# A selective-scan block with FP4 feed-forward on eight cores: four short strips' B rows through selector matmuls, and the weight rounding moved from VectorE to GpSimd

## The chip, the cores and the metric

The kernel runs on all 8 cores of one Trainium2 chip. The metric is the device time of the slowest core in microseconds (us). Three timed runs of the kernel before gave 90.41 us in the median (89.83 to 90.49). TensorE is called PE, VectorE DVE, ScalarE ACT, GpSimd POOL and SyncE SP in the rows.

## The reference, cut to what matters

The input is four sequences of 512 tokens with 128 features. Two layers follow each other, each with a layer norm ahead of it and behind it and a residual:

```
x = x + layernorm(mamba_block(layernorm(x)))
x = x + layernorm(fp4_ffn(layernorm(x)))

mamba_block:  delta = softplus(dt @ dt_w + dt_b)
              h[t]  = exp(delta[t] * A[n]) * h[t-1] + delta[t] * u[t] * B[t, n]     for 16 states n
              y[t]  = sum over n of h[t, n] * C[t, n]
fp4_ffn:      every block of 16 values is divided by max|block| / 6, rounded to the grid
              0, 0.5, 1, 1.5, 2, 3, 4, 6, and multiplied by the scale again;
              this is done to the activations and to the weights w_gate, w_up and w_down
```

Two parts matter here: the product `delta * u * B` of each state, called dB, and the rounding of the three weight matrices. The rounding of a block is: divide (`wraw`), form |w| times 2^22, take the maximum of that and a floor, add the value, subtract the maximum again (which rounds), multiply by the scale.

## The kernel before, in words

Each core works on a window of 512 tokens (four tiles of 128) and writes two tiles of them, called j = 0 (tile 1) and j = 1 (tile 3). Channels lie on the partitions, in two halves (`dt` 0 and 1).

**The scan stage.** The state recursion runs along the time axis in DVE scans. The work is cut into 20 strips: strips 0 to 3 are states 0 to 3 over the first 256 tokens (short), strips 4 to 15 are states 4 to 15 over all 512 tokens (full), strips 16 to 19 are states 0 to 3 over the second 256 tokens (short). A strip has two steps, one for each half of the channels, so there are 40 steps. For each strip, ACT makes the decay `exp(delta*A)` into PSUM (L476, ring of three banks), somebody makes dB in SBUF (128x512 for a short strip, 128x1024 for a full one, ring of `HR` = 6), DVE scans (L935), PE transposes the states, ACT weighs them with C (L494, `hc`), PE adds them up by transposes into PSUM.

**Who makes dB.** The row B[n] is needed on all 128 partitions. For the first `OWN` = 2 strips PE spreads it with a matmul against a selector (`sel`, L654) and DVE multiplies out of PSUM (L909). For all others SP writes the B rows to DRAM (L277) and reads them back broadcast to all partitions (`Bbc`, L271), and POOL multiplies (L241). SP first reads rows 2 and 3 of the first half (`b_early`), then the full rows 4 to 15 with two in flight (`b_both`), then the second halves of rows 0 to 3.

**The order on each engine** is written out by hand: every engine walks through the same steps h = 0, 1, 2, ..., and the table `PLACE` says at which step a piece of other work stands. Entries from `yg` on are counted from the end of the tile's strips (32 for j = 0, 40 for j = 1). A semaphore wait in a piece holds up all that stands behind it on that engine.

**The weights.** POOL divides them (L341). ACT lifts each third (gate, up, down) into a PSUM bank (`wM`, steps 9, 13, 17, L505). DVE rounds it in two instructions with the floor's maximum inside them (steps 10, 14, 18, L942 and L943). POOL multiplies by the scales (`w_mult`, step 38, L369). At step 52 PE transposes all three, ACT copies the results to SBUF (L510, L514), and the gate matmul of j = 0 waits for all of it.

**The tail.** After the scans comes a chain of small steps for j = 0 and j = 1, interleaved: product with the gate (`yg`, L950), output projection, moments, 1/sqrt on POOL (`rs3`, L373), z1 (L973), moments, `rs4`, FP4 rounding of the activations on DVE (L1002, L1006, L1011), gate and up matmuls, FP4 rounding of the hidden values (L1028, L1032, L1036, L1041), `hqT` transposes, down matmul, moments, `rs5` (L400), output. PE issues unused transposes ahead of some pieces (`WARM`, `IDLE`). On POOL `rs3` of j = 0 stands at step 38, behind the last dB and behind `w_mult`.

Of the kernel before, what the change touches and what calls it, by code (L numbers as in the profile page):

```python
# [18 lines left out]
    cp=(1, 3), Ct=(2, 5), w_lift=(9, 13, 17), w_round=(10, 14, 18), w_mult=(38, 38, 38), wT=(52,), wTe=(52,), oT=(21,), oTe=(22,), oc=(22,), oce=(24,),  # L19
# [13 lines left out]
OWN = 2  # L33
# [11 lines left out]
def program(nc, x_d, head_d, mix_d, dtw_d, row_d, w_gate, w_up, w_down, out_d):  # L45
# [63 lines left out]
    with ctx:  # L109
# [36 lines left out]
        wt = sb("wt", [P, WW])  # L146
# [975 lines left out]
```

## Time and profile before

| | |
|---|---|
| median of three timed runs | 90.41 us (89.83 to 90.49) |
| the profiled execution's own time | 90.36 us |
| span of its slowest core (core 6) | 88.5 us; all cores 87.1 to 88.5 us |
| busy: PE, DVE, ACT, POOL | 64.2, 73.4, 56.5, 55.5 us |
| POOL dB products, L241 | 18 instructions, 35.2 us |
| DVE scans, L935 | 24 of 128x512, 8 + 8 of 128x256: 27.2, 4.9 and 5.3 us |
| weight rounding and scaling | DVE L942 x3 and L943 x3, POOL L369 x3 |

The span runs from the first to the last instruction of a core; 1.9 us of the profiled execution lie around it. A row of the timeline reads: start, duration, engine, line, operation, output<-inputs with shapes, how many instructions were merged, and in brackets how long the engine was idle before it and for whom. Merged instructions overlap a little at their ends, so the start-to-start distance, not the duration, is the pace of an engine that runs without a gap.

### The profile page before, as it was taken

The page shows a single profiled execution, that of the slowest core. Times are in us where ns is not written, and L with a number is a line of the kernel's source. Part 1 is how long each engine was busy: PE and PEld are TensorE (multiplying, and loading weights), DVE is VectorE, ACT ScalarE, POOL GpSimd, SP SyncE. Part 2 cuts the span into 40 slices and gives each one's busy share as a digit, 9 for nine tenths or more (in the row PEclk, how much of TensorE's full clock was granted, in tenths as well). Part 3 has the DMA queues.
Part 4 walks back from the last instruction along what each step waited for, and adds up shares of the span by engine and source line. Part 5 has one row for each costly group of instructions (what it writes and reads, how often), then busy time and mean ns, then how long its engine had stood idle before and what let it go on. Part 6 is the DMA issues. An engine that isn't in the chain of part 4 may idle for free.

```text
span 88.5 us, 1353 instructions; the slowest of 8 cores (87.1 to 88.5 us)
## 1 busy us (share of the span) xinstructions
PE 64.2 (73%) x377; PEld 50.1 (57%) x377; DVE 73.4 (83%) x158; ACT 56.5 (64%) x120; POOL 55.5 (63%) x65
## 2 busy tenths in 40 slices
PE   2977799991549165848989677769979579879830
PEld 2965694480324045727768666655759449559720
DVE  2465599897775999999999999999979888789841
ACT  1364764979959776988969999899781631512100
POOL 5079600447399999999999999995038582003120
PEclk9999999999855555555557999999999999999999
DMA  0764640007838657758840000000000000000000
GB/s 12 153 94 137 127 111 0 7 15 86 270 56 161 135 153 177 138 139 129 221 125 0 0 0 0 7 0 0 0 4 0 0 0 0 0 11 0 0 30 30
DMA packets 5372, 5.59 MB, mean 63 GB/s; under 512 B 650, under 2 KB 3828, under 8 KB 5364
## 3 DMA queue, kind: packets, MB, share of 16 engines
q1 hardware_dynamic: 4948, 5.35, 27.7%
q10 hardware_dynamic: 416, 0.16, 0.7%
q8 instruction: 3, 0.05, 0.3%
q14 instruction: 5, 0.04, 0.2%
HBM read 5.34 MB, written 0.16 MB: 62 GB/s over the span
## 4 chain that ended last, share of the span: by engine, by line
DVE 40%; issue 17%; POOL 13%; PE 12%; DMA 10%; ACT 4%; POOLq 1%; ACTq 1%; SPq 0%; DVEq 0%
DVE hs L935 23%; POOL dB L241 8%; DMA Bbc<-b_rows 6%; PE bank L552 5%; DMA head<-in_head 4%; PE bank L619 2%; PE bank L603 2%; POOL rs L377 2%; DVE st L915 1%; POOL rs L373 1%; DVE hhx L1028 1%; DVE mv L916 1%; DVE amax L1020 1%; ACT acc L427 1%; PE bank L610 1%
## 5 line engine op out<-in xcount | busy, mean ns | idle before, releaser
L241 POOL TENSOR_TENSOR dB<-du,Bbc 128x1024 f32<-128x1024 f32 (+1 forms) x18 | 35.2, 2004 | 1.9 <-DMA Bbc<-b_rows 1.9
L476 ACT ACTIVATE bank<-delta,negA 128x512 f32<-128x512 f32 (+1 forms) x40 | 23.9, 604 | 6.6 <-DVE hs L935 5.3
L935 DVE TENSOR_TENSOR_SCAN hs<-bank,dB 128x512 f32<-128x512 f32 x24 | 27.2, 1201 | 1.0 <-POOL dB L241 1.0
L552 PE MATMUL bank<-ident 128*128 128x128 f32 x134 | 19.3, 295 | 1.7 <-POOL ones L306 1.7
L552 PE MATMUL bank<-ident,hs 128*128 128x128 f32 x56 | 12.3, 348 | 9.4 <-DVE hs L935 9.4
L552 PEld LDWEIGHTS bank<-ident 128*128 128x128 f32 x134 | 17.1, 153 | 2.7 <-POOL ones L306 1.7
L552 PEld LDWEIGHTS bank<-ident,hs 128*128 128x128 f32 x56 | 7.8, 174 | 13.5 <-DVE hs L935 13.0
L552 PE MATMUL bank<-ident,hc 128*128 128x128 f32 x64 | 13.8, 342 | 0.3 <-ACT hc L494 0.2
L494 ACT ACTIVATE hc<-bank,Ct 128x256 f32<-128x256 f32 x31 | 13.1, 460 | 0.0
L552 PEld LDWEIGHTS bank<-ident,hc 128*128 128x128 f32 x64 | 9.7, 178 | 1.5 <-ACT hc L494 1.1
L341 POOL TENSOR_TENSOR wraw<-wraw,recip_w 128x384 f32<-128x384 f32 (+1 forms) x3 | 2.4, 820 | 6.4 <-DVE recip_w L878 6.4
L935 DVE TENSOR_TENSOR_SCAN hs_cut<-bank,dB 128x256 f32<-128x256 f32 x8 | 4.9, 675 | 1.6 <-POOL dB L241 1.1
L865 DVE SCALAR_TENSOR_TENSOR acc<-bank,head,acc 128x256 f32<-128x256 f32 (+3 forms) x12 | 4.8, 479 | 1.1 <-ACT acc L427 1.1
L935 DVE TENSOR_TENSOR_SCAN hs<-bank,hs_cut,dB 128x256 f32<-128x256 f32 x8 | 5.3, 730 | 0.0
L396 POOL TENSOR_SCALAR sc<-amax 128x22 f32<-128x22 f32 x2 | 0.7, 340 | 6.0 <-DVE amax L1020 6.0
L400 POOL TENSOR_TENSOR rs<-ve,halves 128x1 f32<-128x1 f32 x2 | 1.4, 676 | 4.9 <-DVE ve L1051 4.9
L373 POOL TENSOR_TENSOR rs<-ve,halves 128x1 f32<-128x1 f32 x2 | 1.1, 556 | 5.0 <-DVE ve L968 5.0
L552 PE MATMUL bank<-ident,hs_cut 128*128 128x128 f32 x8 | 2.5, 410 | 2.1 <-DVE hs_cut L935 1.9
L795 PE MATMUL bank<-wguT,hfT 128*128 128x352 f32 x8 | 2.9, 481 | 0.8 <-issue 0.4
L545 ACT ACTIVATE hqT<-bank 128x256 f32<-128x256 f32 x2 | 0.8, 384 | 3.8 <-PE bank L552 3.8
L552 PEld LDWEIGHTS bank<-ident,hs_cut 128*128 128x128 f32 x8 | 1.1, 188 | 3.3 <-DVE hs_cut L935 3.3
L603 PE MATMUL bank<-hT,head 128*128 128x256 f32 (+1 forms) x8 | 2.2, 403 | 0.7 <-ACT hT L442 0.3
(147 smaller groups left out, 109.4 us busy)
## 6 DMA issues: line engine op xcount, KB each, us to landing
Bbc<-b_rows SPq DMA_DIRECT2D x15, 256.0 KB, 4.3
head<-in_head SPq DMA_DIRECT2D x2, 128.0 KB, 2.5
wraw<-in_w_down SPq DMA_DIRECT2D x1, 176.0 KB, 3.6
xs<-in_x ACTq DMA_DIRECT2D x1, 128.0 KB, 2.9
xs<-in_x SPq DMA_DIRECT2D x1, 128.0 KB, 2.5
wraw<-in_w_gate SPq DMA_DIRECT2D x1, 128.0 KB, 2.4
wraw<-in_w_up SPq DMA_DIRECT2D x1, 128.0 KB, 2.7
outboth<-in_mix SPq DMA_DIRECT2D x1, 128.0 KB, 3.8
```

Of the source, the lines that this page charges most:

```text
L241: return engine.tensor_tensor(dB[:, i % HR, :, cols], du[:, :, cols], row, ALU.mult)
L341: nc.gpsimd.tensor_tensor(blocks(wraw[:, PART[s]]), blocks(wraw[:, PART[s]]), spread(recip_w[:, PBLK[s]]), ALU.mult).then_inc(S["wx_ready" ...
L373: nc.gpsimd.tensor_tensor(rs345[:, j, 0, 0:1], ve345[:, j, 0, 0:1], halves[:, 2:3], ALU.pow).then_inc(S["rs3"], 1)
L377: nc.gpsimd.tensor_tensor(rs345[:, j, 1, 1:2], ve345[:, j, 1, 1:2], halves[:, 3:4], ALU.pow).then_inc(S["least4"], 1)
L476: nc.scalar.activation(bank[DECAY[h % 3]][:, cols], delta[:, dt, cols], ACT.Exp, scale=negA[:, dt, state:state + 1]).then_inc(S["dA_ready" ...
L494: last = nc.scalar.activation(hc[:, k % HC, j], bank[TURNED[k % 2]][:, j * DI:(j + 1) * DI], ACT.Copy, scale=Ct[:, j, state:state + 1])
L552: return nc.tensor.matmul(out, src, ident[0:m, 0:m], start=start, stop=stop, is_transpose=True)
L603: nc.tensor.matmul(bank[BANK["xin", c, dt]][:, 0:(c + 1) * W - first], inw[:, dt * P:(dt + 1) * P], hT[:, first:(c + 1) * W], start=True, ...
L619: last = nc.tensor.matmul(bank[BANK["xp", c]][0:NX, 0:W], xpw[:, dt], u[:, dt, chunk(c)], start=(dt == 0), stop=(dt == DT - 1))
L795: nc.tensor.matmul(bank[n][:, 0:F], hfT[:, j], wguT[:, m, :], start=True, stop=True).then_inc(S[f"{piece}_ready"], 1)
L865: nc.vector.scalar_tensor_tensor(into, bank[BANK["xin", c, dt]][:, begin:begin + W - skip], taps[:, dt, HALO - lag:TAPS - lag], into, ALU. ...
L935: nc.vector.tensor_tensor_scan(states(i, dt, cols), bank[DECAY[h % 3]][:, cols], dB[:, i % HR, dt, cols], first, ALU.mult, ALU.add).then_i ...
```

## The change

1. `OWN` goes from 2 to 4: PE now spreads B for all four short first strips, and DVE makes their dB. Two spread rows share a PSUM bank, and DVE waits for all four matmuls before the first product. The early broadcast of rows 2 and 3 (`b_early`) is gone; SP waits for both DRAM writes and then reads the full rows at once.
2. The rounding of the weights leaves DVE. ACT lifts into a new SBUF tile `wlift` at the same steps 9, 13, 17. POOL does the rest in four instructions a third: maximum, add, subtract, multiply, with a wait on its own semaphore after each of the first three.
3. Gate and up (s = 0, 1) are done at step 38, ahead of `rs3` of j = 0. The down third is split: maximum and add at step 64, subtract and multiply at step 72. PE transposes gate and up at step 52 and down at step 72; ACT copies down at step 69. The down matmul of j = 0, and not the gate matmul, waits for the down third.

```diff
-    cp=(1, 3), Ct=(2, 5), w_lift=(9, 13, 17), w_round=(10, 14, 18), w_mult=(38, 38, 38), wT=(52,), wTe=(52,), oT=(21,), oTe=(22,), oc=(22,), oce=(24,),
+    cp=(1, 3), Ct=(2, 5), w_lift=(9, 13, 17), w_round=(38, 38), w_half=(64,), w_rest=(72,), wT=(52, 72), wTe=(52, 69), oT=(21,), oTe=(22,), oc=(22,), oce=(24,),
-OWN = 2
+OWN = 4
...
             for c in range(C):
                 sp.wait_ge(dtB[c], 1)
                 sp.dma_start(b_rows[:, chunk(c)], xdbl[0:NS, chunk(c)]).then_inc(b_out[c], 16)
-            sp.wait_ge(b_out[0], 16)
-            for q in range(OWN // BR, SPLIT // BR):
-                spread_rows(q * BR, BR, chunk(0), b_early[q])
-            sp.wait_ge(b_out[1], 16)
+            for c in range(C):
+                sp.wait_ge(b_out[c], 16)
...
+            def half_rounded(s):
+                pool.wait_ge(S["wM_ready"], s + 1)
+                link(nc.gpsimd.tensor_scalar(wlift[:, PART[s]], wlift[:, PART[s]], FLOOR, None, ALU.max))
+                link(nc.gpsimd.tensor_tensor(wt[:, PART[s]], wraw[:, PART[s]], wlift[:, PART[s]], ALU.add))
+
+            def rounded(s):
+                link(nc.gpsimd.tensor_tensor(wt[:, PART[s]], wt[:, PART[s]], wlift[:, PART[s]], ALU.subtract))
+                nc.gpsimd.tensor_tensor(blocks(wt[:, PART[s]]), blocks(wt[:, PART[s]]), spread(sc_w[:, PBLK[s]]),
+                                        ALU.mult).then_inc(S["wq_ready"], 1)
...
-                for s in due(h, "w_mult"):
-                    pool.wait_ge(S["wr_ready"], s + 1)
-                    nc.gpsimd.tensor_tensor(blocks(wt[:, PART[s]]), blocks(wt[:, PART[s]]), spread(sc_w[:, PBLK[s]]),
-                                            ALU.mult).then_inc(S["wq_ready"], 1)
+                for s in due(h, "w_round"):
+                    half_rounded(s)
+                    rounded(s)
+                for _ in due(h, "w_half"):
+                    half_rounded(2)
+                for _ in due(h, "w_rest"):
+                    rounded(2)
...
-                    nc.scalar.activation(bank[BANK["wM", s]][:, 0:PART[s].stop - PART[s].start], wraw[:, PART[s]], ACT.Abs,
-                                         scale=MAGIC).then_inc(S["wM_ready"], 1)
+                    nc.scalar.activation(wlift[:, PART[s]], wraw[:, PART[s]], ACT.Abs, scale=MAGIC).then_inc(S["wM_ready"], 1)
...
             for n in range(OWN):
-                nc.tensor.matmul(bank[BANK["bB", n]][:, 0:W], sel[:, n], xdbl[0:NS, chunk(0)], start=True,
+                nc.tensor.matmul(bank[BANK["bB", n]][:, chunk(n // 2)], sel[:, n], xdbl[0:NS, chunk(0)], start=True,
...
             for i in range(OWN):
-                dve.wait_ge(S["bB_ready"], i + 1)
+                dve.wait_ge(S["bB_ready"], OWN)
...
-                for s in due(h, "w_round"):
-                    dve.wait_ge(S["wM_ready"], s + 1)
-                    lifted = bank[BANK["wM", s]][:, 0:PART[s].stop - PART[s].start]
-                    link(nc.vector.scalar_tensor_tensor(wt[:, PART[s]], lifted, FLOOR, wraw[:, PART[s]], ALU.max, ALU.add))
-                    nc.vector.scalar_tensor_tensor(wt[:, PART[s]], lifted, FLOOR, wt[:, PART[s]], ALU.max,
-                                                   ALU.subtract, reverse1=True).then_inc(S["wr_ready"], 1)
```

On POOL, from the dB products to the 1/sqrt of j = 0 (`rs`), before:

```order
L341 TENSOR_TENSOR wraw<-wraw,recip_w 128x352
L241 TENSOR_TENSOR dB<-du,Bbc 128x2x256 x2
L241 TENSOR_TENSOR dB<-du,Bbc 128x1024 x12
L241 TENSOR_TENSOR dB<-du,Bbc 128x2x256 x4
L369 TENSOR_TENSOR wt<-wt,sc_w 128x384 x2
L369 TENSOR_TENSOR wt<-wt,sc_w 128x352
L373 TENSOR_TENSOR rs<-ve,halves 128x1
```

The same place now:

```order
L338 TENSOR_TENSOR wraw<-wraw,recip_w 128x352
L240 TENSOR_TENSOR dB<-du,Bbc 128x1024 x12
L240 TENSOR_TENSOR dB<-du,Bbc 128x2x256 x4
L343 TENSOR_SCALAR wlift<-wlift 128x384
L344 TENSOR_TENSOR wt<-wraw,wlift 128x384
L347 TENSOR_TENSOR wt<-wt,wlift 128x384
L348 TENSOR_TENSOR wt<-wt,sc_w 128x384
L343 TENSOR_SCALAR wlift<-wlift 128x384
L344 TENSOR_TENSOR wt<-wraw,wlift 128x384
L347 TENSOR_TENSOR wt<-wt,wlift 128x384
L348 TENSOR_TENSOR wt<-wt,sc_w 128x384
L382 TENSOR_TENSOR rs<-ve,halves 128x1
```

Two short products are gone ahead of the full ones, and eight instructions stand where three stood, ahead of the first `rs`.

On POOL, from the activation scale of j = 1 (`sc`, 128x8) to the end of the hidden scales (`sc`, 128x22), now:

```order
L401 TENSOR_SCALAR sc<-amax,rs 128x8
L343 TENSOR_SCALAR wlift<-wlift 128x352
L344 TENSOR_TENSOR wt<-wraw,wlift 128x352
L405 TENSOR_SCALAR sc<-amax 128x22
L347 TENSOR_TENSOR wt<-wt,wlift 128x352
L348 TENSOR_TENSOR wt<-wt,sc_w 128x352
L405 TENSOR_SCALAR sc<-amax 128x22
```

Before, the two 128x22 scales followed the 128x8 one with nothing between them; now two instructions of the down third stand before the first and two behind it.

On PE, from the gate and up matmuls of j = 1 to the transposes of the hidden values of j = 0 (`hht`), now:

```order
L802 MATMUL bank<-wguT,hfT 128x352 x2
L559 MATMUL bank<-ident,wt 128x128 x2
L559 MATMUL bank<-ident,wt 96x128
L559 MATMUL bank<-ident 128x128 x8
L559 MATMUL bank<-ident,hht 128x128 x2
```

The three transposes of the down third (`wt`) stood before the 18 warm transposes of step 54; they now stand between the up matmul of j = 1 and the 8 warm transposes.

## Rows read from the trace of the kernel before

**Rows 1.** The page, its first line.
```profile
span 88.5 us, 1353 instructions; the slowest of 8 cores (87.1 to 88.5 us)
```

**Rows 2.** Timeline of POOL: start, us, instruction, merged count, [idle before <- releaser].
```profile
23.45 1.27 POOL L241 TENSOR_TENSOR dB<-du,Bbc 128x512 f32<-128x512 f32 x1 [1.86 <-DMA Bbc<-b_rows]
...
25.90 2.36 POOL L241 TENSOR_TENSOR dB<-du,Bbc 128x1024 f32<-128x1024 f32 x1
...
53.66 2.52 POOL L241 TENSOR_TENSOR dB<-du,Bbc 128x512 f32<-128x512 f32 x2
...
58.59 2.40 POOL L369 TENSOR_TENSOR wt<-wt,sc_w 128x384 f32<-128x384 f32 x3
65.50 0.55 POOL L373 TENSOR_TENSOR rs<-ve,halves 128x1 f32<-128x1 f32 x1 [4.52 <-DVE ve L968]
```

**Rows 3.** Timeline of DVE, the scan stage.
```profile
24.82 2.49 DVE L935 TENSOR_TENSOR_SCAN hs_cut<-bank,dB 128x256 f32<-128x256 f32 x4 [1.06 <-POOL dB L241]
28.36 3.53 DVE L935 TENSOR_TENSOR_SCAN hs<-bank,dB 128x512 f32<-128x512 f32 x3 [1.04 <-POOL dB L241]
31.80 0.53 DVE L942 SCALAR_TENSOR_TENSOR wt<-bank,wraw 128x384 f32<-128x384 f32 x1
...
32.85 4.55 DVE L935 TENSOR_TENSOR_SCAN hs<-bank,dB 128x512 f32<-128x512 f32 x4
...
58.31 2.65 DVE L935 TENSOR_TENSOR_SCAN hs<-bank,hs_cut,dB 128x256 f32<-128x256 f32 x4
...
65.35 0.42 DVE L950 TENSOR_TENSOR yg<-bank,zs 128x256 f32<-128x256 f32 x1
```

**Rows 4.** Timeline of DVE, its own dB products.
```profile
19.50 1.28 DVE L909 TENSOR_TENSOR dB<-du,bank 128x512 f32<-128x512 f32 x2
```

**Rows 5.** Timeline of SP, broadcast reads; then landing times, by the tile.
```profile
19.16 1.84 SPq L271 DMA_DIRECT2D Bbc<-b_rows  x2
24.02 0.98 SPq L271 DMA_DIRECT2D Bbc<-b_rows  x2
...
DMA to landing us min/median/max: 3.2/4.3/5.2
```

**Rows 6.** POOL instructions by line (ns min/median/max), and one of the timeline.
```profile
L341 POOL TENSOR_TENSOR wraw<-wraw,recip_w x3: 783/838/839, 16.8 to 20.8; 128x384 f32<-128x384 f32 x2, 128x352 f32<-128x352 f32 x1
L336 POOL TENSOR_SCALAR diagD<-ident,head x2: 368/368/369, 9.7 to 10.0; 128x128 f32<-128x128 f32 x2
L386 POOL TENSOR_SCALAR x<-z,shift x2: 615/616/616, 66.6 to 70.8; 128x128 f32<-128x128 f32 x2
72.91 0.35 POOL L392 TENSOR_SCALAR sc<-amax,rs 128x8 f32<-128x8 f32 x1 [0.17 <-POOL rs L379]
```

**Rows 7.** One line of DVE (ns min/median/max); then timelines of DVE and POOL.
```profile
L876 DVE TENSOR_SCALAR recip_w<-amax_w x2: 188/494/801, 15.9 to 17.6; 128x48 f32<-128x48 f32 x1, 128x22 f32<-128x22 f32 x1
17.62 0.80 DVE L876 TENSOR_SCALAR recip_w<-amax_w 128x22 f32<-128x22 f32 x1
17.56 0.84 POOL L341 TENSOR_TENSOR wraw<-wraw,recip_w 128x384 f32<-128x384 f32 x1
81.17 0.52 DVE L1032 SCALAR_TENSOR_TENSOR hht<-gth,hhx 128x352 f32<-128x352 f32 x1
81.31 0.81 POOL L400 TENSOR_TENSOR rs<-ve,halves 128x1 f32<-128x1 f32 x1 [1.40 <-DVE ve L1051]
```

**Rows 8.** Timeline of the tail, DVE and PE.
```profile
73.43 0.29 DVE L1002 SCALAR_TENSOR_TENSOR ht<-hlift,hx 128x128 f32<-128x128 f32 x1 [0.38 <-ACT hlift L531]
75.43 0.53 DVE L1028 TENSOR_TENSOR hhx<-hh,recip 128x352 f32<-128x352 f32 x1
77.02 1.04 PE L552 MATMUL bank<-ident 128*128 128x128 f32 x8
78.22 0.55 PE L552 MATMUL bank<-ident,hht 128*128 128x128 f32 x3 [0.16 <-DVE hht L1041]
```

**Rows 9.** PE's timeline; then windows: us, PE busy (x), granted clock, DMA share, GB/s.
```profile
67.76 2.13 PE L552 MATMUL bank<-ident 128*128 128x128 f32 x18
70.86 0.33 PE L552 MATMUL bank<-ident,ht 128*128 128x128 f32 x1 [0.97 <-DVE ht L1011]
72.86 2.35 PE L552 MATMUL bank<-ident 128*128 128x128 f32 x20
...
21.00:22.00 1.00, 0.16 (x1) 1.00 1.17 130
...
23.00:24.00 1.00, 0.28 (x2) 0.82 1.00 385
```

More of the change, by code:

```diff
@@ L145, in program @@
         wraw = sb("wraw", [P, WW])
-        wt = sb("wt", [P, WW])
+        wt, wlift = sb("wt", [P, WW]), sb("wlift", [P, WW])
         amax_w, recip_w, sc_w = sb("amax_w", [P, WB]), sb("recip_w", [P, WB]), sb("sc_w", [P, WB])
@@ L194, in program @@
                  "delta_ready du_ready du_late z_ready zs_ready h0_ready dA_ready dB_pool scan_done "
-                 "hT2_ready hc_ready hc_used wx_scaled wx_ready wM_ready wr_ready wq_ready hfM_ready hhM_ready wT_ready wT_read "
+                 "hT2_ready hc_ready hc_used wx_scaled wx_ready wM_ready wq_ready hfM_ready hhM_ready wT_ready wT_read "
                  "yg_ready oT_ready oTe_ready oc_ready outsr_ready ot_ready sr_ready y2s_ready y3_ready r_ready "
@@ L203, in program @@
         b_out = [sem(f"b_out{c}") for c in range(C)]
-        b_early = [sem(f"b_early{q}") for q in range(SPLIT // BR)]
         b_late = [sem(f"b_late{q}") for q in range(SPLIT // BR)]
@@ L361, in _ @@
                     else:
-                        pool.wait_ge((b_late if a > 0 else b_early)[state // BR], 16)
+                        pool.wait_ge(b_late[state // BR], 16)
                     if i >= HR:
@@ L501, in _ @@
                     act.wait_ge(S["wx_ready"], s + 1)
-                    act.wait_ge(S["cp_ready"], C)
-                    if s > 0:
-                        act.wait_ge(S["wr_ready"], s)
-                    nc.scalar.activation(bank[BANK["wM", s]][:, 0:PART[s].stop - PART[s].start], wraw[:, PART[s]], ACT.Abs,
-                                         scale=MAGIC).then_inc(S["wM_ready"], 1)
-                for _ in due(h, "wTe"):
-                    for s in range(2):
-                        act.wait_ge(S["wT_ready"], s + 1)
-                        nc.scalar.activation(wguT[:, s, :], bank[BANK[f"w{s}", 0]][:, 0:F],
-                                             ACT.Copy).then_inc(S["wT_read"], 1)
-                    act.wait_ge(S["wT_ready"], 3)
-                    for i, (f, m) in enumerate(FT):
-                        nc.scalar.activation(wdT[0:m, i, :], bank[BANK["w2", 0]][0:m, i * DM:(i + 1) * DM],
-                                             ACT.Copy).then_inc(S["wT_read"], 1)
+                    nc.scalar.activation(wlift[:, PART[s]], wraw[:, PART[s]], ACT.Abs, scale=MAGIC).then_inc(S["wM_ready"], 1)
+                for down in due(h, "wTe"):
+                    if not down:
+                        for s in range(2):
+                            act.wait_ge(S["wT_ready"], s + 1)
+                            nc.scalar.activation(wguT[:, s, :], bank[BANK[f"w{s}", 0]][:, 0:F],
+                                                 ACT.Copy).then_inc(S["wT_read"], 1)
+                    else:
+                        act.wait_ge(S["wT_ready"], 3)
+                        for i, (f, m) in enumerate(FT):
+                            nc.scalar.activation(wdT[0:m, i, :], bank[BANK["w2", 0]][0:m, i * DM:(i + 1) * DM],
+                                                 ACT.Copy).then_inc(S["wT_read"], 1)
                 for _ in due(h, "oTe"):
@@ L710, in _ @@
                     freed[n] = (S["C_ready"], j + 1)
-                for _ in due(h, "wT"):
-                    pe.wait_ge(S["wq_ready"], 3)
-                    for s in range(3):
+                for down in due(h, "wT"):
+                    for s in ((2,) if down else (0, 1)):
+                        pe.wait_ge(S["wq_ready"], s + 1)
                         n = BANK[f"w{s}", 0]
@@ L729, in _ @@
                     pe.wait_ge(S["outw_in"], 16)
-                    pe.wait_ge(S["wr_ready"], 3)
+                    pe.wait_ge(S["C_ready"], C)
                     claim(n)
@@ L791, in _ @@
                         if j == 0:
-                            pe.wait_ge(S["wT_read"], 2 + NF)
+                            pe.wait_ge(S["wT_read"], m + 1)
                         pe.wait_ge(S["hfT_ready"], j + 1)
@@ L814, in _ @@
                     n = BANK["down", j]
+                    if j == 0:
+                        pe.wait_ge(S["wT_read"], 2 + NF)
                     pe.wait_ge(S["hqT_act"], j + 1)
```

2 lines of the change are left out of this document (1 added, 1 removed), and 4 rows, old and new, of the table BANK.

## The prediction

> **What bounds the kernel now.** I read the page first, for the span [rows 1] and the busy tenths: POOL and DVE are both full from about 24 to 58 us. Then the chain of waits, which in that stretch changes back and forth between DVE scans and POOL products: neither engine alone sets the pace, both do. So I read the two timelines. POOL starts its first product at 23.45, when a broadcast read lands, and then has no gap until its last multiply of the weights at 58.59 + 2.40 = 60.99 [rows 2]. A full product takes (53.66 - 25.90) / 12 = 2.31 us from start to start, a short one (58.59 - 53.66) / 4 = 1.23 us. Behind that POOL is idle for 4.52 us, until DVE has the variance that its 1/sqrt (rs3 of j = 0, at 65.50) needs. DVE has two gaps of 1.06 and 1.04 us, each ended by a product, then none from 28.36 to its last scans [rows 3]. Rounding one weight third costs it 32.85 - 31.80 = 1.05 us.
>
> So ahead of 65.5 us the scans on DVE set the end, with 4.5 us of slack on POOL. Behind it comes a tail of small dependent steps, mostly DVE, which begins with rs3 of j = 0 and lasts 88.5 - 65.5 = 23.0 us.
>
> **DVE's side of the change.** Removed: three roundings, 3 x 1.05 = 3.15 us less what the shorter third saves, about 3.1. Added: two products of 0.64 [rows 4], and a wait for four spreading matmuls instead of one (two more, about 0.4 us, an estimate from the 0.37 us of one matmul record). First product at 19.9, four of them to 22.45, eight short scans at 2.49 / 4 = 0.62 [rows 3] to 27.4, where the first full scan starts instead of at 28.36. The gain is 1.0 + 3.1 = 4.1 us: strip 16 is scanned from 54.2 instead of 58.31, and the variance for rs3 of j = 0 would be there at 65.4 - 4.1 = 61.3. ACT's lifts stand at the same steps and cost nothing as long as the decays stay ahead. More PE work at 19 us lies beside DVE's products.
>
> **POOL's side.** Its first product waits for full row 4. Before, two short rows landed first, the full row at 24.02 [rows 5], where SP goes on to its next read. Without the early read in the way I take 0.6 us less, 23.4; the bounds are 19.16 + 3.2 = 22.4 and 24.0. Two short products of 1.23 are gone, so the last product ends at 23.4 + 12 x 2.31 + 4 x 1.23 = 56.1.
>
> Now come eight instructions instead of three. Add and subtract read two whole tensors as the products do: one of 512 columns takes 1.27, one of 1024 takes 2.36 [rows 2], which is 0.18 fixed plus 2.13 ns a column, so 1.00 us for 384. The multiply with a spread scale is 0.84 (L341) [rows 6]. The maximum has one tensor input and no row of its own: by L336 (0.368 for 128 columns) it is 0.18 + 3 x 0.19 = 0.75, by L386 (0.616) 0.18 + 3 x 0.44 = 1.49; I take 0.8, nearer to L336, since L386 ran beside DVE moments and may hold a wait. Each of three waits on its own result leaves 0.17 us (the idle ahead of L392) [rows 6]. A third is 0.8 + 1.0 + 1.0 + 0.84 + 0.5 = 4.15 us, the bounds are 3.55 (add and subtract at 0.84, gaps at 0.1) and 4.85. Two thirds take 8.3 us (7.1 to 9.7) and end at **64.4** (63.2 to 65.8).
>
> rs3 of j = 0 stands behind them. So POOL, not DVE, now sets its time: 64.4 instead of 65.50. Of DVE's 4.1 us, **1.1 us** are left; DVE waits 3 us in front of z1 of j = 0, and everything behind it in its order waits too.
>
> The one-input maximum is where a page speaks. The Trainium skill, GPSIMD Engine Reference, section Engine selection, says that one-input operations on GpSimd run at about line rate, while two-input ones are about twice as slow as VectorE's. By it the maximum would be nearer 0.5 us than 0.8, as an estimate, and the forecast 0.6 us lower.
>
> **The tail.** The down third's four instructions come in the middle of it. They are short of slack in two ways.
>
> First, DVE instructions. A DVE instruction on SBUF did not run beside a POOL one: L876 on 22 columns took 0.80 us where its other instance on 48 took 0.19; it started 0.06 us behind a POOL multiply and ended 0.02 us behind it [rows 7]. The other way round, L400 on POOL took 0.81 us when it started under L1032, with both its inputs in SBUF. Before, POOL's tail instructions are tiny. Now the maximum (0.75 for 352 columns) starts at about 72.1, behind the scale of j = 1, and holds up L1002 of j = 1, due at 73.43 - 1.1 = 72.3, by 0.4 us; the add (0.93) holds up L1006 by 0.5; the subtract holds up L1028, due at 75.43 - 1.1 + 0.9 = 75.2 [rows 8], by about 0.65; the multiply L1032 by 0.1. Together **1.6 us**, bounds 0 and 2.1. All these stand on DVE's dense chain.
>
> The Trainium skill, SBUF — State Buffer, section Who interferes with whom, says the same more strictly: a VectorE instruction with two SBUF inputs and a GpSimd one that reads SBUF share one port pair, and the later one is blocked until the other is done. By it the four waits sum to 2.1 us, and the result would be 0.5 us higher.
>
> Second, PE's down transposes wait for POOL's last multiply, at about 77.3, and the 8 warm transposes (1.04 us) come behind them, so the hidden transposes could start at 78.7. With the 1.6 us above, DVE has their input at 78.22 - 1.1 + 1.6 = 78.7: this wait is covered by the other. Without the blocks it would cost 0.6 us on its own.
>
> **Sum.** -1.1 + 1.6 = +0.5 us on the profiled execution's 90.36: **90.9 us**. That execution lies 0.05 us under the median. About 1% is what a measurement of this kernel can tell from no change, so I call under 89.5 faster and over 91.3 slower. The forecast is no change, with its own range of 90.1 to 91.7.
>
> **Rivals.**
>
> *The clock falls in the tail (slower).* PE's warm transposes of step 54 follow the transposes of the up weights, which POOL now delivers at 64.4, so they end near 67.2 (18 take 2.13); the next matmul (hfqT of j = 0) comes at 70.86 - 1.1 = 69.8. PE is idle for 2.6 us, where it was idle for 0.97 [rows 9], and before that another 1.5 us, waiting for the weights. At 21 to 24 us, with a similar lull (0.16 of a microsecond busy, later 0.28), the granted clock went from full (2.4 GHz) to half (1.2 GHz) [rows 9]. Half the clock would stretch the 20 warm transposes (2.35 us) and the gate and up matmuls before them, and PE's slack there is under 1 us; I price it at 1.2 us, between 0.3 and 2.4: 92.1. It decides once the clock falls before 70 us on a core that is not ahead of the others. Against it: the tail is dense on both sides of the lull.
>
> *POOL's prices are high (slower).* With 4.85 us a third, rs3 comes at 65.8, and the down third costs 0.4 more: 90.36 + 0.3 + 2.0 = 92.7.
>
> *The blocks do not bite (faster, little).* Only L876 showed a held-up DVE instruction, and it has a single tensor input. If those with two pass, 0.6 us for PE's wait is left: 90.36 - 1.1 + 0.6 = 89.9.
>
> *POOL's block is cheap and the row lands early (faster).* With 3.55 us a third and 0.7 us less for the landing, rs3 is at 62.5: 90.36 - 3.0 + 1.6 = 89.0. POOL decides as long as its block ends behind 61.3, where DVE would.
>
> *The change does not unload DVE.* The order of the instructions shows that it does.
>
> **Chances.** Forecast 0.38, clock 0.22, high prices 0.08, no blocks 0.15, cheap block 0.17. From the spread of each: faster 0.24 (cheap block 0.14, no blocks 0.07, forecast 0.03), same 0.39, slower 0.37 (clock 0.20, prices 0.07, forecast 0.10). The range that leaves out 2 in 10 is 89.0 to 92.5.
>
> **What would show it.** POOL: first product at 22.4 to 24.0, last dB end near 56.1, the eight instructions 8.3 us, no idle before rs3 of j = 0. DVE: no gap in the scans from 20 to 59 us, an idle of about 3 us before z1 of j = 0 with POOL as its releaser. Tail: the instructions that are L1002, L1006 and L1028 in the kernel before longer than 0.29, 0.29 and 0.53 us. PE: granted clock 1.0 or less at 67 to 75 us. The prediction is wrong if rs3 of j = 0 is ready before its variance, if the two-input DVE instructions keep their durations under POOL's, or if the tail behind rs3 is not near 23.0 + 1.6 us long.

## The result and the profile after

| | before | after |
|---|---|---|
| median (fastest to slowest), four runs each | 90.45 us (89.83 to 90.57) | 92.44 us (91.97 to 93.54) |
| profiled execution, its own time | 90.36 us | 91.97 us |
| spans of its cores | 87.1 to 88.5 us | 87.3 to 90.1 us |

The ratio of after to before is 1.0214, with a 95% interval of 1.0148 to 1.028: 1.9 us slower. Some executions of every kernel are slower as a whole; all ratios leave them out, the medians do not. The profiled execution is 1.6 us slower. The page of after, first lines and the clock of PE (tenths of 2.4 GHz in 40 slices of 2.25 us):

```profile
span 90.1 us, 1363 instructions; the slowest of 8 cores (87.3 to 90.1 us)
...
PEclk9999999995555555799999999999999759999995
...
L240 POOL TENSOR_TENSOR dB<-du,Bbc 128x1024 f32<-128x1024 f32 (+1 forms) x16 | 32.8, 2086 | 3.0 <-DMA Bbc<-b_rows 3.0
```

The drop to 7 and 5 in slices 32 and 33 (70 to 74 us) is new. Three stretches of a core add up to its span, so they are compared first: up to the start of POOL's first dB product (**start**), from there to `rs3` of j = 0 (**A**), and from there to the end (**tail**). In us, by core:

| core | 0 | 1 | 2 | 3 | 4 | 5 | 6 | 7 |
|---|---|---|---|---|---|---|---|---|
| before: start | 22.9 | 23.0 | 23.0 | 23.2 | 22.4 | 22.1 | 23.5 | 22.5 |
| before: A | 42.1 | 42.0 | 42.0 | 42.1 | 42.0 | 42.0 | 42.0 | 42.1 |
| before: tail | 22.9 | 23.0 | 23.0 | 22.9 | 23.0 | 23.0 | 23.0 | 23.0 |
| after: start | 23.5 | 23.7 | 23.2 | 22.4 | 23.0 | 21.9 | 22.9 | 23.4 |
| after: A | 42.0 | 41.6 | 41.2 | 41.3 | 41.2 | 41.2 | 41.2 | 41.3 |
| after: tail | 24.2 | 24.8 | 24.2 | 25.9 | 24.2 | 24.2 | 24.6 | 24.2 |

From core 6 before to core 1 after, the slowest of each, that is +0.2 - 0.4 + 1.8 = +1.6 us. Five cores have the same tail of 24.2; three have more.

**Stretch A.** Timeline of POOL on core 1 of after, in the columns of [rows 2]:

```profile
23.66 4.67 POOL L240 TENSOR_TENSOR dB<-du,Bbc 128x1024 f32<-128x1024 f32 x2 [2.61 <-DMA Bbc<-b_rows]
28.69 28.17 POOL L240 TENSOR_TENSOR dB<-du,Bbc 128x1024 f32<-128x1024 f32 x14 [0.36 <-DMA Bbc<-b_rows]
...
61.07 1.20 POOL L343 TENSOR_SCALAR wlift<-wlift 128x384 f32<-128x384 f32 x1
62.35 1.00 POOL L344 TENSOR_TENSOR wt<-wraw,wlift 128x384 f32<-128x384 f32 x1
63.42 0.99 POOL L347 TENSOR_TENSOR wt<-wt,wlift 128x384 f32<-128x384 f32 x1
64.49 0.84 POOL L348 TENSOR_TENSOR wt<-wt,sc_w 128x384 f32<-128x384 f32 x1
65.29 0.57 POOL L382 TENSOR_TENSOR rs<-ve,halves 128x1 f32<-128x1 f32 x1
```

The last row has no bracket: the 4.52 us that POOL waited there before [rows 2] are gone, and POOL is full up to its 1/sqrt. DVE now waits for it instead (same core):

```profile
61.82 0.15 DVE L969 TENSOR_SCALAR ve<-mv 128x1 f32<-128x1 f32 x1
65.89 0.38 DVE L974 SCALAR_TENSOR_TENSOR z<-res,rs,xs 128x128 f32<-128x128 f32 x1 [3.57 <-POOL rs L382]
```

The 0.36 us in the second POOL row is a wait for a later broadcast row. Before, POOL waited for a row once on every core; now it waits twice on cores 0 and 1, the only two with A above 41.3.

**Tail, on an ordinary core.** Timelines of POOL and DVE on core 0 of after:

```profile
73.20 1.09 POOL L343 TENSOR_SCALAR wlift<-wlift 128x352 f32<-128x352 f32 x1
73.41 0.42 DVE L1003 SCALAR_TENSOR_TENSOR ht<-hlift,hx 128x128 f32<-128x128 f32 x1 [0.38 <-ACT hlift L538]
74.18 0.28 DVE L1007 SCALAR_TENSOR_TENSOR ht<-hlift,ht 128x128 f32<-128x128 f32 x1
74.38 0.94 POOL L344 TENSOR_TENSOR wt<-wraw,wlift 128x352 f32<-128x352 f32 x1
74.81 0.65 DVE L1012 TENSOR_TENSOR ht<-ht,sc 128x128 f32<-128x128 f32 x1
75.81 0.93 POOL L347 TENSOR_TENSOR wt<-wt,wlift 128x352 f32<-128x352 f32 x1
75.91 1.21 DVE L1029 TENSOR_TENSOR hhx<-hh,recip 128x352 f32<-128x352 f32 x1
```

L1012 is L1011 in the kernel before (its core 6):

```profile
74.70 0.28 DVE L1011 TENSOR_TENSOR ht<-ht,sc 128x128 f32<-128x128 f32 x1
```

L1003 took 0.13 us more than in [rows 8], L1029 0.68 more, and L1012 0.37 more than this row. Together that is 1.18 us, the 24.2 - 23.0 of this core.

**Tail, where the clock falls.** Windows of 2 us. The fields are the busy time of PE, of its weight loads, of DVE, ACT and POOL, each with its number of instructions, then granted clock, DMA share and GB/s; core 0, then core 3 of after:

```profile
64.00:66.00 2.00, 0.84 (x5) 0.50 (x4) 0.00 (x0) 0.00 (x0) 1.92 (x3) 0.50 0.00 0
66.00:68.00 2.00, 2.00 (x12) 2.00 (x11) 1.76 (x8) 0.00 (x0) 1.51 (x5) 0.50 0.00 0
68.00:70.00 2.00, 2.00 (x11) 1.85 (x9) 1.86 (x10) 1.01 (x3) 1.33 (x3) 0.50 0.00 0
70.00:72.00 2.00, 0.99 (x5) 0.48 (x4) 1.70 (x9) 0.28 (x1) 1.44 (x4) 0.93 0.00 0
...
66.00:68.00 2.00, 0.30 (x3) 0.06 (x1) 1.87 (x10) 0.80 (x3) 1.33 (x4) 1.00 0.00 0
68.00:70.00 2.00, 0.49 (x2) 0.23 (x2) 1.73 (x8) 0.49 (x2) 1.44 (x4) 0.70 0.00 0
70.00:72.00 2.00, 2.00 (x4) 1.25 (x5) 1.04 (x5) 0.47 (x2) 1.83 (x4) 0.50 0.00 0
72.00:74.00 2.00, 2.00 (x10) 1.64 (x9) 1.52 (x4) 0.20 (x1) 1.47 (x2) 0.50 0.00 0
```

A granted clock of 1.00 is 2.4 GHz, 0.50 is 1.2 GHz. Before, it was 1.00 on all eight cores from 60 to 76 us; now it falls on all eight. On cores 0, 2, 4, 5 and 7 it falls about where PE waits for the up weights and lies over the unused transposes, which have time to spare: no cost. On cores 1 and 3 it falls after them, and on core 6 a second time after them; there it lies over the gate and up matmuls of j = 0, on which ACT and DVE wait. PE on core 1:

```profile
65.39 0.52 PE L559 MATMUL bank<-ident,wt 128*128 128x128 f32 x3 [1.54 <-POOL wt L348]
65.75 2.13 PE L559 MATMUL bank<-ident 128*128 128x128 f32 x18
70.66 0.33 PE L559 MATMUL bank<-ident,ht 128*128 128x128 f32 x1 [2.79 <-DVE ht L1012]
71.40 2.69 PE L802 MATMUL bank<-wguT,hfT 128*128 128x352 f32 x4 [0.41 <-issue]
```

The four gate and up matmuls took 2.69 us, where those of j = 1 took 1.45 at full clock. By their tails, against 24.2, core 1 lost 0.6 us, core 6 0.4 and core 3 1.7. Why the clock falls at one place on one core and at another on the next stays open.

### The profile page after: what moved, and what is told of

It is laid out like the page before. It is cut to its first block, busy times and chain, and to the rows that moved or that the text cites. A ratio compares the mean times of both kernels' runs of the same rounds, so it can differ in the third digit from the quotient of the medians.

```text
span 90.1 us, 1363 instructions; the slowest of 8 cores (87.3 to 90.1 us)
## 1 busy us (share of the span) xinstructions
PE 65.1 (72%) x381; PEld 50.0 (55%) x381; DVE 73.9 (82%) x156; ACT 55.9 (62%) x120; POOL 62.8 (70%) x72
## 3 DMA queue, kind: packets, MB, share of 16 engines
q1 hardware_dynamic: 4676, 5.08, 22.5%
## 4 chain that ended last, share of the span: by engine, by line
DMA 30%; POOL 19%; PE 17%; issue 14%; DVE 12%; ACT 2%; SPq 1%; POOLq 1%; DVEq 0%
DMA Bbc<-b_rows 29%; PE bank L559 7%; POOL dB L240 6%; PE bank L802 3%; POOL wlift L343 3%; POOL wt L347 2%; POOL wt L344 2%; PE bank L626 2%; PE bank L610 2%; DVE hhx L1029 2%; POOL wt L348 2%; DMA b_rows<-xdbl 2%; POOL rs L382 1%; SPq L270 1%; DVE amax L1021 1%
## 5 line engine op out<-in xcount | busy, mean ns | idle before, releaser
L240 POOL TENSOR_TENSOR dB<-du,Bbc 128x1024 f32<-128x1024 f32 (+1 forms) x16 | 32.8, 2086 | 3.0 <-DMA Bbc<-b_rows 3.0
L485 ACT ACTIVATE bank<-delta,negA 128x512 f32<-128x512 f32 (+1 forms) x40 | 23.7, 604 | 2.8 <-DVE hs L944 2.3
L559 PE MATMUL bank<-ident,hs 128*128 128x128 f32 x56 | 11.5, 328 | 8.2 <-DVE hs L944 8.2
L559 PE MATMUL bank<-ident,hc 128*128 128x128 f32 x64 | 12.6, 317 | 0.4 <-ACT hc L503 0.4
L559 PEld LDWEIGHTS bank<-ident,hc 128*128 128x128 f32 x64 | 8.6, 164 | 1.8 <-ACT hc L503 1.4
L409 POOL TENSOR_TENSOR rs<-ve,halves 128x1 f32<-128x1 f32 x2 | 1.4, 687 | 4.9 <-DVE ve L1052 4.9
L802 PE MATMUL bank<-wguT,hfT 128*128 128x352 f32 x8 | 4.1, 656 | 0.8 <-issue 0.4
L538 ACT ACTIVATE hlift<-hx 128x128 f32<-128x128 f32 x2 | 0.6, 306 | 5.4 <-DVE hx L999 5.4
L974 DVE SCALAR_TENSOR_TENSOR z<-res,rs,xs 128x128 f32<-128x128 f32 x2 | 0.8, 375 | 3.7 <-POOL rs L382 3.7
L343 POOL TENSOR_SCALAR wlift<-wlift 128x384 f32<-128x384 f32 (+1 forms) x3 | 3.5, 1154 | 0.0
L544 ACT ACTIVATE hfT<-bank 128x128 f32<-128x128 f32 x2 | 0.6, 278 | 4.4 <-PE bank L559 4.4
```

The lines of the kernel that those rows point to most:

```text
L240: return engine.tensor_tensor(dB[:, i % HR, :, cols], du[:, :, cols], row, ALU.mult)
L343: link(nc.gpsimd.tensor_scalar(wlift[:, PART[s]], wlift[:, PART[s]], FLOOR, None, ALU.max))
L485: nc.scalar.activation(bank[DECAY[h % 3]][:, cols], delta[:, dt, cols], ACT.Exp, scale=negA[:, dt, state:state + 1]).then_inc(S["dA_ready" ...
L559: return nc.tensor.matmul(out, src, ident[0:m, 0:m], start=start, stop=stop, is_transpose=True)
L802: nc.tensor.matmul(bank[n][:, 0:F], hfT[:, j], wguT[:, m, :], start=True, stop=True).then_inc(S[f"{piece}_ready"], 1)
```

## The experiments

### The two halves of the change, each alone

The first kernel has the four strips on DVE (`OWN = 4`, no early read) and rounds the weights as before. The second rounds on POOL and leaves the strips.

```diff
-OWN = 4
+OWN = 2
...
-            for c in range(C):
-                sp.wait_ge(b_out[c], 16)
+            sp.wait_ge(b_out[0], 16)
+            for q in range(OWN // BR, SPLIT // BR):
+                spread_rows(q * BR, BR, chunk(0), b_early[q])
+            sp.wait_ge(b_out[1], 16)
```

(That is the second against the change. The first is the kernel before with the opposite edit.)

> One half of the change alone: four short strips' B from the selector, DVE's products, no early broadcast; the weights are rounded on VectorE as before. Theory (the loss comes from the rounding on GpSimd): the scans start about 1.0 us earlier, three roundings of 1.05 us stay on DVE, POOL has slack, rs3 of j = 0 moves 1.0 us forward, the tail keeps its 23.0 us: ratio to before 0.989 (0.983 to 0.995). Rival (the first full row is what is late, and POOL sets the pace from it on): POOL's last multiply ends before 59 us anyway, so it would need a landing 4 us later to lose anything; ratio 1.00 or more would speak for it.

Measured: 90.99 us (90.04 to 91.66) against 90.54 for before. The tail was 23.0 on all cores, A 40.3 to 42.2. But on core 0 POOL started its first product at 25.6, the others at 21.9 to 23.4. That core issued its write of the B rows at 18.2 us, the others at 14.5 to 15.6: it was late before the spreading, the products and the reads that this half changes. The four runs gave no ratio, so the same kernel was run again with more of them:

> The four strips on VectorE alone, weights rounded on DVE as before, once more with more rounds. DVE's gain of 4.1 us cannot show as a whole, because DVE still rounds and POOL's first product still waits for the full row. Theory: tail 23.0 on all cores, A 40.3 to 42.2, first product spread over 22 to 25.6, time 90.2 us, ratio 0.99 to 1.00. Rival (the late first row in one core was chance, and the half alone gains): 88.8, ratio 0.98.

Measured: 90.13 us (88.97 to 91.54, 12 runs) against 90.56; ratio 0.9915 (0.9876 to 0.9955). This half alone is a gain, the small one of the theory, though here too two cores issued the write late (16.9 and 17.2 us). DVE on core 1 shows what it is made of:

```profile
19.52 2.48 DVE L906 TENSOR_TENSOR dB<-du,bank 128x512 f32<-128x512 f32 x4 [0.47 <-PE bank L651]
21.91 4.75 DVE L932 TENSOR_TENSOR_SCAN hs_cut<-bank,dB 128x256 f32<-128x256 f32 x8
26.58 3.44 DVE L932 TENSOR_TENSOR_SCAN hs<-bank,dB 128x512 f32<-128x512 f32 x3
```

Products, short scans and full scans follow without a gap; the two gaps of [rows 3], 1.06 and 1.04 us, are gone. DVE alone sets `rs3` here: on all 16 cores of the two traces `rs3` comes 44.1 us behind DVE's first product, wherever POOL's first product stands (45.4 to 46.3 us before). So a later landing (first products from 21.6 to 25.6) costs nothing in this kernel, and what makes a core slow is a late start of DVE's products.

That start has a new wait in it. DVE began 4.1 us behind the issue of the B write on every core before. With four spreading matmuls to wait for it begins at 4.5 us, and on 6 of these 16 cores at 4.7 to 5.5. PE on core 1 of `own4_again`, which belongs to the rows above; then PE and DVE on its core 7:

```profile
18.17 1.24 PE L651 MATMUL bank<-xdbl,sel 16*128 16x256 f32 x5
...
18.11 2.06 PE L651 MATMUL bank<-xdbl,sel 16*128 16x256 f32 x5
20.28 2.48 DVE L906 TENSOR_TENSOR dB<-du,bank 128x512 f32<-128x512 f32 x4 [1.29 <-PE bank L651]
```

On core 1 the granted clock was still 1.00 until 21 us; on core 7 it was 0.69 between 18 and 19 us and 0.50 behind that, and the same matmuls took 2.06 us.

> The other half alone: two strips from the selector and the early broadcast as before, the weights rounded on GpSimd with the down third apart. Theory: POOL's products end at 58.6 as before, the eight instructions now measured at 4.23 us a third end at 67.1, rs3 of j = 0 is 1.6 us later than before, the tail is 1.3 us longer by held-up VectorE instructions and 0 to 1.7 by the clock: ratio 1.032 to 1.050. Rival (the two halves are independent and each costs half of the measured 2%): ratio near 1.01.

Measured: 94.25 us (93.53 to 94.93), ratio 1.0428 (1.0376 to 1.048). A was 43.7 on all cores, the tail 24.2 to 24.9. POOL on core 2:

```profile
23.38 35.27 POOL L241 TENSOR_TENSOR dB<-du,Bbc 128x512 f32<-128x512 f32 x18 [1.31 <-DMA Bbc<-b_rows]
58.57 1.24 POOL L346 TENSOR_SCALAR wlift<-wlift 128x384 f32<-128x384 f32 x1
```

The 18 products take 35.27 us where 16 take 32.8, so everything behind comes 2.5 us later: 43.7 - 41.2. The halves don't add (-0.9% and +4.3%, together +2.1%): with the rounding on POOL, POOL sets `rs3`, and there the two products that the other half takes from it count in full. The loss is all in the rounding.

### The clock

Ten unused transposes between gate's and up's, and 20 more ahead of the transposes of the activations (`hfqT` of j = 0), all in time in which PE waits:

```diff
-WARM = {("hfqT", 1): 20, ("hqT", 1): 28, ("hfqT", 0): 18, ("hqT", 0): 8}
+WARM = {("hfqT", 1): 20, ("hqT", 1): 28, ("hfqT", 0): 38, ("hqT", 0): 8}
...
+                        if s == 1:
+                            warm(Y[1], 10)
```

> The changed kernel with 30 more unused transposes on TensorE in the tail: 10 between the gate and the up transposes of the weights (they fill the wait for POOL's last multiply) and 20 behind them. Theory (the lull lowers the clock, and on the cores where it is low during the gate and up matmuls of j = 0 the tail is 0.6 to 1.7 us longer): granted clock 1.0 from 60 us on, tail of the slowest core 24.2 instead of 24.8 to 25.9, ratio to before 1.004 to 1.014, against 1.021 of the changed kernel. Rival (the slowest core is slow for the late rs3 alone): ratio unchanged at 1.02.

Measured: the tail was 24.2 us on all eight cores, the three that were slowed in the change included. The window that showed 0.50 on core 3 of after, on the same core of this run:

```profile
70.00:72.00 2.00, 2.00 (x17) 1.74 (x16) 1.55 (x6) 0.78 (x2) 1.80 (x3) 1.00 0.00 0
```

So the clock's part of the tail, 0 to 1.7 us by core, is caused by PE's lull, and transposes whose result nobody uses take it away. The time was 92.64 us (91.26 to 93.11; ratio 1.0139, 1.0051 to 1.0228), which by itself shows no gain: the first products of the profiled execution began at 22.0 to 25.7, three cores behind 24. The latest again issued its write of the B rows late, at 18.5 us. On core 5 the clock still fell, from 64 to 70 us, at no cost.

### The down third's rounding out of the tail

Its maximum, add and subtract are left out, and its multiply stands ahead of POOL's first product. Nothing of it is left in the tail.

```diff
+            pool.wait_ge(S["wx_ready"], 3)
+            nc.gpsimd.tensor_tensor(blocks(wt[:, PART[2]]), blocks(wraw[:, PART[2]]), spread(sc_w[:, PBLK[2]]),
+                                    ALU.mult).then_inc(S["wq_ready"], 1)
...
-                for _ in due(h, "w_half"):
-                    half_rounded(2)
-                for _ in due(h, "w_rest"):
-                    rounded(2)
```

> The changed kernel without the down third's maximum, add and subtract (left out: that third is not rounded), its multiply moved into POOL's idle time before the first row lands. Theory (POOL's long instructions in the tail hold up VectorE): L1003/L1007 and L1029 back at 0.29 and 0.53 us, tail 1.3 us shorter, ratio 1.004 to 1.010; the clock may still fall. Rival (they only fill waits that are there anyway, as for the ACT lift): tail shorter by 0.3 us at most, ratio above 1.017.

Measured: 93.53 us (91.88 to 95.11), ratio 1.0217 (1.0119 to 1.0315): in the time, nothing came back. The trace shows two reasons. In this execution the first products began at 23.6 to 24.5 and A was 41.3 to 42.8, by later rows; the slowest core has 24.5 + 42.2 + 24.7. (The same edit in the next run began at 22.1 to 23.8.) And only cores 3, 5 and 7 have a tail of 23.0; the others have 24.4 to 24.7. DVE on core 3, then the windows of core 3 and of core 6:

```profile
74.87 0.28 DVE L1011 TENSOR_TENSOR ht<-ht,sc 128x128 f32<-128x128 f32 x1
75.60 0.52 DVE L1028 TENSOR_TENSOR hhx<-hh,recip 128x352 f32<-128x352 f32 x1
...
72.00:74.00 2.00, 2.00 (x13) 1.53 (x13) 1.42 (x6) 0.78 (x2) 1.26 (x3) 1.00 0.00 0
...
72.00:74.00 2.00, 2.00 (x10) 1.70 (x9) 1.55 (x7) 0.77 (x2) 0.81 (x2) 0.63 0.00 0
74.00:76.00 2.00, 2.00 (x12) 2.00 (x11) 1.61 (x6) 0.00 (x0) 0.37 (x1) 0.51 0.00 0
```

The held-up DVE instructions are back at 0.28 and 0.52 us, worth 1.2 us where the clock holds; where it falls over the gate and up matmuls, it takes 1.4 to 1.7 us itself. One cost had been removed and the other had grown, from three cores to five. If that is so, both edits together must bring the tail to 23.0 everywhere:

> The change with both edits at once: the added warm transposes of the clock test, and the down third's maximum, add and subtract left out with its multiply ahead of the first row. Theory (two separate costs in the tail, 1.2 us of POOL blocks on every core and 0 to 1.7 us of clock on some): the granted clock is 1.00 from 60 to 76 us on all cores or nearly all, the tail behind rs3 of j = 0 is 23.0 us on all of them, A stays near 41.2, and the time is about 1.2 us under the run with the warm transposes alone on the same first-row landing, 91.3 us. Rival (one cost only, in which blocks and clock replace each other): tails of 23.6 to 24.2.

Measured: tail 23.0 on all eight cores, A 41.2 to 41.4 (42.0 on the one core that waited for a row twice), 90.85 us (90.31 to 91.61, 10 runs), ratio 1.0062 (1.0022 to 1.0102). The rival with one shared cost is excluded: the two add. (The clock still fell on core 2, at 62 to 66 us, at no cost.) By the two ratios they are 1.5% of the 2.1%, give or take some 0.8% by their intervals.

### POOL as the bound of stretch A

Gate's and up's maximum, add and subtract are left out; the two multiplies and the down third stay.

```diff
-                    half_rounded(s)
-                    rounded(s)
+                    nc.gpsimd.tensor_tensor(blocks(wt[:, PART[s]]), blocks(wraw[:, PART[s]]), spread(sc_w[:, PBLK[s]]),
+                                            ALU.mult).then_inc(S["wq_ready"], 1)
```

> The changed kernel with the maximum, add and subtract of gate and up left out (these two thirds are not rounded, only multiplied at step 38). In the runs so far the span of each core is the start of POOL's first product, plus the time from it to rs3 of j = 0 (42.0 before, 41.2 changed, 43.7 with the rounding alone), plus the tail behind it. Theory (rs3 is late because it stands behind POOL's eight instructions): without six of them POOL ends 33.3 + 1.7 = 35 us after its first product, DVE needs 37.2 to 38.5, so rs3 comes 37.2 to 38.5 after the first product and follows DVE's variance; the tail stays at 24.2 (plus the clock). Rival (DVE's scans are what holds it, POOL's block only hides behind them): 41 again.

Measured, a single execution: 89.05 us against 90.74 (90.33 to 91.62) for before. A fell from 41.2 to between 37.5 and 38.5, and POOL on core 2 waits again:

```profile
56.33 1.65 POOL L374 TENSOR_TENSOR wt<-wraw,sc_w 128x384 f32<-128x384 f32 x2
61.66 0.55 POOL L382 TENSOR_TENSOR rs<-ve,halves 128x1 f32<-128x1 f32 x1 [3.69 <-DVE ve L969]
```

So POOL's six instructions of 6.8 us set `rs3` in the change. Without them DVE does, 2.7 to 3.7 us earlier behind the first product. That is the gain the change makes on DVE and cannot cash in.

### Less of the rounding on POOL, and the row in halves

POOL idles for some 6 us before `rs3` in the kernel with only the strips moved, and for 1 to 2 us before its first product. The hybrid uses that: the strips on DVE; of the weights only the gate third on POOL, its maximum and add ahead of the first product, its subtract behind the last; up and down rounded on DVE as before, nothing in the tail.

```diff
+            pool.wait_ge(S["wM_ready"], 1)
+            link(nc.gpsimd.tensor_scalar(wlift[:, :], wlift[:, :], FLOOR, None, ALU.max))
+            link(nc.gpsimd.tensor_tensor(wt[:, PART[0]], wraw[:, PART[0]], wlift[:, :], ALU.add))
...
+                    if s == 0:
+                        link(nc.gpsimd.tensor_tensor(wt[:, PART[0]], wt[:, PART[0]], wlift[:, :], ALU.subtract))
+                    else:
+                        pool.wait_ge(S["wr_ready"], s)
```

> The B half of the change, with the rounding shared: for the gate third ACT lifts ahead of its first decay, POOL takes the maximum and adds in its idle time before the first full row lands (2.3 us), and subtracts and multiplies at step 38; VectorE rounds up and down at steps 14 and 18 as before. Theory: POOL ends 36.3 us after its first product and is not what rs3 waits for; DVE has one rounding less, 1.05 us: from the first product to rs3 40.1 instead of 41.1, tail 23.0, no clock change, ratio 0.980 to 0.995 with the landing's spread. Rival (POOL's 2.3 us do not fit ahead of the landing, or the lift holds up the first decays): first product later by up to 1.3 us, no gain over the B half alone.

Measured: **88.9 us** (87.96 to 89.43) against 90.74, ratio 0.9711 (0.9621 to 0.9801): it beats both kernels. A was 39.1 to 39.7, the tail 23.0 on all cores, the clock 1.00 from 60 us on. POOL on core 0:

```profile
21.37 1.20 POOL L350 TENSOR_SCALAR wlift<-wlift 128x384 f32<-128x384 f32 x1
22.65 0.99 POOL L351 TENSOR_TENSOR wt<-wraw,wlift 128x384 f32<-128x384 f32 x1
23.88 4.67 POOL L241 TENSOR_TENSOR dB<-du,Bbc 128x1024 f32<-128x1024 f32 x2 [0.23 <-DMA Bbc<-b_rows]
...
63.53 0.57 POOL L376 TENSOR_TENSOR rs<-ve,halves 128x1 f32<-128x1 f32 x1 [1.89 <-DVE ve L973]
```

The maximum and add fill the wait for the row (0.23 us are left of it), and POOL has 1.89 us of slack before the 1/sqrt. DVE sets `rs3`: on six cores it comes 43.1 us behind DVE's first product instead of 44.1, which is the one rounding saved (1.05 us [rows 3]). On cores 0 and 1 DVE also waited 0.5 and 0.8 us for a product whose row was late.

Last, the wait for the first full rows: rows 4 and 5 are read in two halves of the tokens, the first as soon as its half is written, and POOL multiplies them in halves. Once on the kernel with the strips alone, once on the hybrid.

```diff
+                spread_rows(SPLIT, BR, chunk(c), b_half[c])
+            for n in range(SPLIT + BR, NS):
```

> The B half of the change alone, but rows 4 and 5 are read in two halves of the time axis: the first halves right behind the first write to DRAM, as the dropped early read was, and POOL makes the first two full strips in four products of half the width. Theory (with the early read gone, POOL's first product waits for a read that is issued 1.3 us later, and the slowest of eight cores takes the latest landing, 25.6 us in the B half alone): first product at 21.2 to 23.5 on all cores, from it to rs3 41.0 to 42.0, tail 23.0, ratio 0.975 to 0.99. Rival (the landing is late by load on the memory, whatever is read first): first products again up to 25 us, ratio about 1.00.

> Both of the above: shared rounding and the first two full rows read and multiplied by halves. Theory: first product at 23.3 at the earliest (POOL's maximum and add end there), rs3 40.0 to 40.5 us behind it, tail 23.0: ratio 0.965 to 0.985. Rival as for each: with the row landing at 22.4 or so, the 2.3 us of rounding push the first product back, and the gain is that of one of the two alone (0.98 to 0.99).

Measured: 89.96 us (89.13 to 90.16; ratio 0.9883, 0.9798 to 0.9969) and 89.52 us (88.56 to 90.04; 0.9824, 0.9735 to 0.9913). The first product came at 21.7 to 22.8 in the former, but A grew to 41.2 to 43.3: `rs3` again came 44.1 us behind DVE's first product on all eight cores, so an earlier start of POOL bought nothing there. In the hybrid POOL's first product cannot start before its maximum and add end, and came at 23.3 to 24.5. The halves did not help (its interval overlaps that of the hybrid, and its median is higher).

## Why the prediction came out as it did

The median of 92.44 fell in the range (89.0 to 92.5), by 0.06 us: that is luck. "Slower" had a chance of 0.37, next to 0.39 for "same". The likeliest case, 90.9 with its own 90.1 to 91.7, did not happen; the time is that of the clock rival (92.1), reached in part by other terms. By its steps:

- **POOL sets `rs3` and DVE waits about 3 us: right.** 3.57 us, and the run without gate's and up's rounding shows it by removal. DVE's variance would have come at 61.3 by the forecast; 61.97 on core 1, where one DVE instruction of the chain (L964) took 0.96 us, against 0.35 on core 3, beside POOL's maximum and add.
- **A third costs 4.15 us: right in the sum** (61.07 - 56.84 = 4.23, both starts of L343), from two misses that cancel. The maximum took 1.18 to 1.20 us, not 0.8; it should have been taken nearer to L386 than to L336 [rows 6]. The wait on an own result left 0.07 to 0.09 us, not 0.17. The Trainium skill, GPSIMD Engine Reference, section Engine selection, puts one-input operations at about line rate; this trace does not agree, as the maximum with one tensor input took longer (1.20) than the add with two (1.00).
- **The first product at 23.4, 0.6 us less than with the early read: wrong.** It came at 21.9 to 23.7 by core, and the slowest core is the one with the latest: 23.66 against 23.45. In addition two cores waited for a later row, and their A is 0.4 and 0.7 us longer. No term stood for that. The steps gave `rs3` 1.1 us earlier; on six cores A did shrink by 0.8, but on the slowest core `rs3` came only 0.2 earlier (65.29 against 65.50). The wait for four spreading matmuls was right at full clock (0.43 us against 0.4), and hidden behind POOL here; the lower clock that lengthens it in other runs has no term.
- **Blocks of 1.6 us: mechanism right, size 0.4 too high.** The tail was 1.2 us longer on cores without a clock cost, and 23.0 again without the down third. The forecast had the maximum hold up L1002 by 0.4; it cost 0.13. The add held up the third of the small instructions (L1012 in the kernel after) for 0.37, not the second (that was so on cores 1 and 3 only). The subtract did what was said (0.68 against 0.65), and the multiply cost nothing. By the Trainium skill, SBUF — State Buffer, section Who interferes with whom, a VectorE instruction with two SBUF inputs contends with a GpSimd one that reads SBUF, and the estimate by it was 2.1 us. The trace agrees for the add and the subtract but is further off that sum: DVE's L1003, with two inputs in SBUF, ran beside POOL's maximum and ended 0.46 us before it.
- **PE's wait for the down third is covered: right, with nothing to spare.** On core 0 the warm transposes ended at 79.24, the input of the hidden transposes was ready at 79.32, and they started at 79.38.
- **The clock holds: wrong.** That it falls was a rival (0.22), with 1.2 us between 0.3 and 2.4. It fell on all eight cores, at or near the place named; three paid, 0.4, 0.6 and 1.7 us. The lull it reasoned from was 2.6 us; 2.79 was measured on core 1. The argument against it, "the tail is dense on both sides of the lull", did not hold.
- **The sum +0.5: wrong in size**, +1.6 in the profiled execution, +2.0 between medians. The four cores without a second wait for a row and without a clock cost (2, 4, 5 and 7) give -0.8 + 1.2 = +0.4 behind their first product, near the forecast. The rest, by the slowest core, is the landing (0.2 where -0.1 was taken, and 0.4 for the second wait) and the clock (0.6).

Underneath lies one habit: the sum was made for one core of one execution, while the time is that of the slowest of eight. In the timed runs behind the ratios the middle core takes 87.9 us before (32 runs) and 88.95 after (3 runs), the slowest 88.7 and 90.1: the distance between them grows from 0.8 to some 1.15 us. It is 1.4 us with the strips alone and with both tail costs out (8 and 10 runs), but 0.55 in the hybrid (2 runs). Three sources show in the traces:

- The time from the B write to POOL's first product, 7.2 to 8.9 us by core in after against 7.5 to 8.3 before.
- The clock at the spreading matmuls, shown above: on 13 of the 32 cores of `own4_only`, `own4_again`, `own4_halves` and `hybrid` DVE starts 0.2 to 1.5 us later by it, on none in after's trace.
- Single cores that issue their B write at 16.7 to 18.5 us instead of 15: 6 of the 88 cores in the traces of the change and its variants (none of the six in after's), none of the 8 before.

The third has its cause in the first 13 us. PE in `gate_up_out`, core 0 (write at 17.4), then core 1 (14.9):

```profile
9.63 2.04 PE L610 MATMUL bank<-hT,head 128*128 128x256 f32 x4 [0.32 <-DVE hT L895]
...
8.45 1.10 PE L610 MATMUL bank<-hT,head 128*128 128x256 f32 x4 [0.32 <-DVE hT L895]
```

On core 0 the first input (`head`) came 1.3 us later (first use at 5.45 against 4.19), and the granted clock was 0.50 from 10 to 12 us, so that the same matmuls took 2.04 instead of 1.10 us. Why that input lands late on some cores was not settled. With one trace of the kernel before, it can't be said either that the variants have such cores more often.

## What to carry to other kernels

Work moved off a full engine gains only up to the next engine's time: lay both timelines to the common point, and move just what the receiver's idle gaps hold (here a third of the rounding, which gave -2.9%, not all of it, which gave +2.1%). An idle stretch of PE that grows, here from 0.97 to 2.79 us ahead of matmuls on the path, is a cost to put in the sum, not beside it, and unused transposes in it were a cheap cure. With several cores, take each landing as its latest core shows it. Two-input work on GpSimd beside a dense VectorE chain has a price for VectorE, here 1.05 us for two of them. And look at which engine's first instruction the common point follows at the same distance on all cores (here DVE's product, by 44.1 us): that engine sets the pace, and an earlier start of another buys nothing.

## What the hardware showed beyond that

- On POOL a maximum of one 128x384 tensor with a constant took 1.18 to 1.24 us, in the scan stage and outside it, and an add of two such tensors 0.99 to 1.00.
- A DVE operation with both tensors in SBUF was held up by POOL's two-input add and subtract and ended 0.14 and 0.38 us behind them (0.65 instead of 0.28, 1.21 instead of 0.53 us), but by POOL's one-input maximum for only 0.13 us.
- The unused transposes were enough to keep the granted clock at 1.00: with 10 and 20 more of them it held from 60 us on, on all cores but one, which was at 0.5 to 0.9 between 64 and 70 us and still had a tail of 24.2.
- The granted clock also fell while PE was busy: in `own4_halves`, core 1, PE was busy for 0.81 to 1.00 of every microsecond from 14 to 18 us, and the clock was 0.50 from 18 us on.
